# Dense half of a graph layer in pieces of 6 nodes instead of 5, constant matmuls in TensorE's planned waits, and a new order

## The chip, the cores and the metric

One core of one Trainium2 chip runs the whole kernel. The metric is the device time of one execution in microseconds. The kernel before has a median of 617.01 us in three runs (615.98 to 622.16).

## The reference

```
def layer(x, src, dst, w):                       # x: 3125 x 256, 50000 edges sorted by dst
    agg = segment_sum(layernorm(x)[src] * w[:, None], dst, 3125)
    x = x + agg @ W.T + b
    y = layernorm(x)
    shared  = relu(relu(y @ sW1 + sb1) @ sW2 + sb2) @ sW3 + sb3
    experts = [relu(relu(y @ eW1[e] + eb1[e]) @ eW2[e] + eb2[e]) @ eW3[e] + eb3[e] for e in range(4)]
    gates = softmax(y @ gW + gb)                 # the two best of 4, softmax over these two
    return x + shared + sum(topw[k] * experts[topi[k]] for k in range(2))
```

All is fp32. About 16 edges end in each node.

## The kernel before, in words

The product with W is drawn ahead of the sum over edges: layernorm(x) @ W^T is made once for 25 tiles of 128 nodes, kept in `xn_all` and stored as a table in memory. What follows adds up weighted rows of that table by destination, and runs the two-layer network with four experts over the sums. Nodes are worked off in 14 units of up to 256 nodes.

The gathered part has the nodes 0 to 2367, the units G0 to G10. Their 300 chunks of 128 edges make 26 batches of 12 (6 in the last two). GpSimd (POOL) fetches the 128 rows of a chunk by an indirect DMA, raw rows of x for the batches 0 to 2 (L804, 36 of them, since the table is not there yet), rows of the table for the others (L820, 264). The rows go into a ring of three batches, `rows`, so POOL may begin the gathers of batch b + 3 when TensorE (PE) has used batch b; it waits for that at each third of a batch, four gathers. VectorE (DVE) makes a mask of weights for the batch, `select` (L1550, L1554), and a matrix of places, `place` (L1562). PE multiplies mask and rows into `window_ps` (`select_batch`, L1117), ScalarE (ACT) copies the result to `windows` (L923), and PE adds the windows to a unit's sum (`merge`, L1153). Raw batches also need the mean and variance of their rows (`row_statistics` on DVE, L1492 and L1496, 24 instructions a batch), a deviation (ACT, L857), a division into the weights (`row_shifts`, L1502 and L1506), and, behind the window, a transpose on PE (`turn_raw`, L1127), a copy (L928), the product with W (`multiply_raw`, L1134) and a copy (L933).

The dense part has the last 757 nodes, the units D0, D1 and D2. Here a piece is `WIN` = 5 consecutive nodes with at most 128 edges, whose records SP loads (L714). DVE splits the records of a block of 16 pieces (nine small instructions, L1570 to L1592), and makes for each piece a one-hot matrix of the source's tile and the node, `high_node` (L1605, 128 x 125). ACT makes the one-hot matrix of the source within its tile, `low_1h`, by an Abs for each piece (L895) and one Relu for a group of `GROUP` = 4 pieces (L899). PE multiplies the two (`build_group`, L1171) into one of two banks, and ACT copies the group into `dense` (`copy_built`, L942). When all groups of a unit are there, PE multiplies `dense` by the 25 tiles of `xn_all` (`multiply`, L1182). Three groups of one-hots are held at a time.

Behind either sum each unit goes through residual (DVE, L1630 to L1638), layernorm (L950, L1644, L1649), transposes, gate logits and layer 1 in three parts (L1204, L1218), layers 2 and 3, and on DVE the ranks of its gates (L1675 on), their mix (L1724 to L1748), and the output sum (L1772).

The order of the instructions on PE, ACT, DVE and SP is not written by hand: `schedule()` places one step after another, with an estimated cost and the times at which its inputs are due. Among the steps that can start at about the same time the smallest rank goes first (`RANKS`, `BUILD_RANKS`, `MULT_RANKS`), and units are opened in `UNIT_ORDER`, at most four at a time. The order is fixed when the kernel is built, and each engine works off its own list in that order. A general path for other inputs stands behind a flag; these inputs take the path described, before and after the change.

```
k >= BANKS: wait s_build_copied         # build_group: two groups back must be copied
k >= RING:  wait s_built, k - RING + 1  # one-hots: three groups back must be built
b >= RING:  wait s_used[slot], b // RING  # POOL: the gathers of b overwrite b - 3
```

## Time and profile before

| | |
|---|---|
| median of 3 runs | 617.01 us (615.98 to 622.16) |
| the profiled execution | 619.03 us, its span 617.3 us |
| mean granted TensorE clock in it | 0.826 |
| gathers on POOL | 264 of the table, 36 raw |
| groups of the dense part | 39, of 153 pieces |

The profiled execution is one more run, with the profiler on. Times in its rows count from the start of the span. PE is TensorE's matmul, PEld its weight load, DVE VectorE, ACT ScalarE, POOL GpSimd, SP SyncE. In a row of a timeline the first number is the start, the second the busy time of the row's instructions together, and the bracket tells how long the engine had idled ahead of it and what released it; "remote" is a release that the profile can't put down to an instruction, "issue" a time in which the engine waited for nothing that is shown. An fp32 matmul stands in the trace as two records. The granted clock is 1.00 at 2.4 GHz and 0.50 at 1.2 GHz.

### The profile page before, as it was taken

Reading aid. Unit: us, or ns where it says so; the run is one execution under the profiler, and the core shown is the slowest. Engines: PE = TensorE matmul, PEld = TensorE weight load, DVE = VectorE, ACT = ScalarE, POOL = GpSimd, SP = SyncE. Lnnn points to the kernel's source line nnn. Section 1 sums busy time; section 2 is a strip of 40 time slices with the busy share of each in tenths; the row PEclk is TensorE's granted clock in tenths of the full one; section 3 lists DMA queues with packets and bytes.
Section 4 is the critical chain, followed back from the end, with each engine's and each line's share of the span. In section 5 each row is a group of like instructions: output and inputs, shape, how many; then the busy total and the mean of one; then the engine's idle time right before and its main releaser. Section 6 shows DMA issues by size and latency. Waiting matters only on the chain.

```text
span 617.3 us, 7803 instructions
## 1 busy us (share of the span) xinstructions
PE 418.0 (68%) x2385; PEld 313.8 (51%) x2385; DVE 238.0 (39%) x992; ACT 215.8 (35%) x516; POOL 290.2 (47%) x312
## 2 busy tenths in 40 slices
PE   6207963242767585667869787488676959569896
PEld 5105752122654454446648666376465736446564
DVE  5411875151416223344443233335125401444352
ACT  3103684103631121156852122466302311143452
POOL 7771054466251551626465573472667346644000
PEclk9565986675886886969969897896998979799996
DMA  8632373333230332314122322221333223323000
GB/s 264 210 112 67 104 225 96 77 88 86 46 94 18 95 70 53 78 27 119 53 86 78 111 87 63 72 87 52 87 101 105 67 68 100 89 61 90 22 18 17
DMA packets 51206, 53.14 MB, mean 86 GB/s; under 512 B 29518, under 2 KB 41306, under 8 KB 51162
## 3 DMA queue, kind: packets, MB, share of 16 engines
q0 software_dynamic: 14400, 39.34, 21.7%
q1 hardware_dynamic: 32794, 9.73, 6.8%
q10 hardware_dynamic: 3968, 3.54, 1.7%
q8 instruction: 21, 0.34, 0.2%
q14 instruction: 23, 0.19, 0.1%
HBM read 46.10 MB, written 6.48 MB: 85 GB/s over the span
## 4 chain that ended last, share of the span: by engine, by line
another core or an unknown queue 34%; PE 33%; issue 11%; DVE 10%; ACT 10%; DMA 1%; ACTq 0%; DVEq 0%
PE hid_ps L1218 7%; PE window_ps L1117 5%; PE agg_ps L1182 4%; ACT low_1h L895 3%; PE tok_ps L1267 3%; ACT h L977 2%; PE hid_ps L1227 2%; DVE high_node L1605 2%; PE tok_ps L1265 2%; PE hid_ps L1231 2%; PE agg_ps L1171 1%; PE build_ps L1171 1%; DVE row_stats L1492 1%; PE mid_ps L1204 1%
## 5 line engine op out<-in xcount | busy, mean ns | idle before, releaser
L820 POOL DMA_INDIRECT rows<-normalised_rows,src_all x264 | 252.8, 957 | 268.0 <-PE window_ps L1117 150.1
L1182 PE MATMUL agg_ps<-xn_all,dense 128*128 128x256 f32 (+1 forms) x300 | 77.0, 403 | 7.2 <-issue 6.5
L1182 PEld LDWEIGHTS agg_ps<-xn_all,dense 128*128 128x128 f32 (+1 forms) x300 | 58.8, 201 | 18.4 <-issue 8.9
L1218 PE MATMUL hid_ps<-xt,ew_sb 128*128 128x256 f32 (+3 forms) x224 | 53.6, 388 | 16.1 <-ACT h L977 9.3
L1605 DVE TENSOR_SCALAR high_node<-iota,hn_f,kept_w 128x125 f32<-128x125 f32 x153 | 42.0, 350 | 56.0 <-remote 27.6
L1117 PE MATMUL window_ps<-rows,select 128*32 128x256 f32 x600 | 51.1, 432 | 17.8 <-DVE select L1554 11.9
L977 ACT ACTIVATE h<-hid_ps,b_sb 128x256 f32<-128x256 f32 (+3 forms) x84 | 32.8, 443 | 86.1 <-remote 60.1
L1218 PEld LDWEIGHTS hid_ps<-xt,ew_sb 128*128 128x128 f32 x224 | 42.0, 209 | 24.6 <-ACT h L977 9.9
L895 ACT ACTIVATE low_1h<-iota,lo_f 128x128 f32<-128x128 f32 x153 | 48.5, 394 | 0.4 <-ACT xn_all L881 0.4
L1171 PE MATMUL build_ps<-high_node,low_1h 128*128 128x125 f32 x154 | 25.7, 318 | 27.7 <-issue 24.3
L1117 PEld LDWEIGHTS window_ps<-rows,select 128*32 128x32 f32 x600 | 20.6, 121 | 41.7 <-issue 21.0
L804 POOL DMA_INDIRECT rows<-in_x,src_first x36 | 35.0, 972 | 11.0 <-issue 10.7
L1171 PEld LDWEIGHTS build_ps<-high_node,low_1h 128*128 128x128 f32 x154 | 22.7, 225 | 32.7 <-issue 29.5
L1171 PE MATMUL agg_ps<-high_node,low_1h 128*128 128x125 f32 x152 | 26.2, 326 | 19.1 <-issue 7.9
L1227 PE MATMUL hid_ps<-h,sw_sb 128*128 128x256 f32 (+3 forms) x56 | 17.4, 442 | 30.0 <-ACT h L977 29.4
L1171 PEld LDWEIGHTS agg_ps<-high_node,low_1h 128*128 128x128 f32 x152 | 23.5, 233 | 23.8 <-issue 13.0
L1062 PE MATMUL agg_ps<-gnn_wt_sb,h 128*128 128x256 f32 x60 | 18.0, 452 | 19.4 <-issue 17.0
L923 ACT ACTIVATE windows<-window_ps 128x256 f32<-128x256 f32 (+1 forms) x26 | 9.9, 379 | 57.6 <-PE window_ps L1117 35.9
L1218 PE MATMUL hid_ps<-xt,sw_sb 128*128 128x256 f32 (+3 forms) x112 | 29.0, 402 | 1.4 <-issue 1.2
L1227 PEld LDWEIGHTS hid_ps<-h,sw_sb 128*128 128x128 f32 x56 | 10.9, 226 | 35.3 <-ACT h L977 31.7
L1267 PE MATMUL tok_ps<-ew_sb,h 128*128 128x256 f32 (+2 forms) x100 | 27.5, 400 | 0.0
L1153 PE MATMUL agg_ps<-windows,place 128*128 128x256 f32 (+1 forms) x100 | 25.8, 404 | 0.3 <-ACT windows L923 0.2
(171 smaller groups left out, 605.4 us busy)
## 6 DMA issues: line engine op xcount, KB each, us to landing
rows<-normalised_rows,src_all POOLq DMA_INDIRECT x264
x_sb<-in_x SPq DMA_DIRECT2D x6, 512.0 KB
normalised_rows<-xn_all ACTq DMA_DIRECT2D x6, 512.0 KB
out<-y SPq DMA_DIRECT2D x10, 256.0 KB
records<-in_rec SPq DMA_DIRECT2D x156, 1.5 KB, 1.7
rows<-in_x,src_first POOLq DMA_INDIRECT x36
ew_sb<-in_ew SPq DMA_DIRECT2D x1, 512.0 KB
x_sb<-in_x SPq DMA_DIRECT2D x2, 256.0 KB
```

The lines of the kernel that those rows point to most:

```text
L804: pool.indirect_dma_start(rows[:, b * BATCH + pos, :], None, x[:, :], bass.IndirectOffsetOnAxis(ap=src_first[:, c:c + 1], axis=0)).then_in ...
L820: pool.indirect_dma_start(rows[:, b % RING * BATCH + pos, :], None, table[:, :], bass.IndirectOffsetOnAxis(ap=src_all[:, c:c + 1], axis=0) ...
L895: last = act.activation(low_1h[:, k % RING, j, :], iota[:, 0:P], ACT.Abs, scale=-1.0, bias=lo_f[:, at + j:at + j + 1])
L977: last = act.activation(u.h1[:, m, 0:tok], by_half(u.hid_ps[k % 2])[:, m % 2, 0:tok], ACT.Relu, bias=b1_sb[:, m:m + 1])
L1117: last = pe.matmul(window_ps[SLOT * g:SLOT * (g + 1), 0:D], select[:, b % RING, j, :], rows[:, b % RING * BATCH + pos, :], start=(i == 0), ...
L1153: last = pe.matmul(sums_of(unit)[:, t * D:(t + 1) * D], place[0:full, b % KEEP, at:at + P], windows[0:full, b % KEEP, :], start=(b == batc ...
L1171: last = pe.matmul(built_in(k)[:, j * width:(j + 1) * width], low_1h[:, k % RING, j, :], high_node[:, k % RING, j, :], start=True, stop=True)
L1182: last = pe.matmul(dense_ps[0:r, t * D:(t + 1) * D], dense[:, h, t * P:t * P + r], xn_all[:, h, :], start=(h == 0 and t == 0), stop=(h == ...
L1218: last = pe.matmul(by_half(u.hid_ps[b % 2])[:, m % 2, 0:tok], w, u.xt[:, k, 0:tok], start=(k == 0), stop=(k == KD - 1))
L1227: pe.matmul(u.hid_ps[1][:, 0:tok], sw2_sb[:, k, :], u.h1[:, k, 0:tok], start=(k == 0), stop=(k == KD - 1))
L1267: pe.matmul(o, u.h2[:, 1 + k, c], ew3_sb[:, k, :], start=False, stop=False)
L1605: last = dve.tensor_scalar(high_node[:, r, j, :], iota[:, 0:HI * WIN], hn_f[:, at:at + 1], kept_w[:, at:at + 1], ALU.is_equal, ALU.mult)
```

## The change

Pieces of the dense part have 6 nodes instead of 5. A unit's 256, 256 and 245 nodes make 43, 43 and 41 pieces (52, 52 and 49 before); groups have 3 pieces, so 15 + 15 + 14 = 44 groups take the place of 39, and blocks of 15 pieces are 9 instead of 12; 132 records are loaded instead of 156. A piece's product has 150 columns instead of 125, a group 450 (500 before). The numbers of the search for each piece's first edge follow (`STEPS_A`, `LOOK`, `PADDED`, the banded count).

The planner gets a new step, `fill`: where PE's predicted wait ahead of a step is over 0.7 us, it puts in n matmuls of 128 x 256 with two constants (`gnn_wt_sb` and `ident`), written to the half of `window_ps` that no one reads any more, with n = (wait - 0.25) / 0.44. A fill waits until the windows of all batches issued so far have been copied. There are 24 fills with 47 matmuls: 14 matmuls between batches 0 and 1, 2 behind batch 3, 12 in the batches 10 to 14, and 19 later. The planner no longer charges for a slow clock, and has new costs for the dense steps. The ranks are new throughout, three units are open at a time instead of four, and D1 is opened ahead of G3 and G4.

```diff
-WIN = 5
+WIN = 6
-GROUP = 4
-BLOCK = 16
-STEPS_A, STEPS_B, LOOK = 7, 8, 12
+GROUP = 3
+BLOCK = 15
+STEPS_A, STEPS_B, LOOK = 6, 8, 13
-PADDED = 408
+PADDED = 412
...
-UNIT_ORDER = "G0 G1 G2 D0 G3 G4 D1 G5 G6 D2 G7 G8 G9 G10"
-RANKS = {"open": 4, "near": 0.05, "behind": 1.0, "dve_behind": 0.23, "act_behind": 0.2,
+UNIT_ORDER = "G0 G1 G2 D0 D1 G3 G4 G5 G6 D2 G7 G8 G9 G10"
+RANKS = {"open": 3, "near": 0.05, "behind": 0.13, "dve_behind": 0.37, "act_behind": 1.15,
...
-COLD_AFTER, COLD = 1.9, 3.5
+FILL_FROM, FILL_US, FILL_LEFT = 0.7, 0.44, 0.25
...
-        if engine == "pe":
-            if begin - free["pe"] > COLD_AFTER:
-                cold = begin + COLD
-            took += min(took, max(0.0, cold - begin) / 2)
+        if engine == "pe" and begin - free["pe"] > FILL_FROM:
+            order["pe"].append(("fill", nxt["batch"], int((begin - free["pe"] - FILL_LEFT) / FILL_US)))
...
+            def fill(batches, n):
+                pe.wait_ge(s_begin, len(DENSE))
+                if batches:
+                    pe.wait_ge(s_windows, batches)
+                for _ in range(n):
+                    pe.matmul(window_ps[:, D:2 * D], ident[:, :], gnn_wt_sb[:, 0, :], start=True, stop=True)
...
-                                 [list(cols.ap[0]), [STEPS_A * 0 + 5, STEPS_A], [0, STEPS_B], [1, LOOK]])
+                                 [list(cols.ap[0]), [WIN * STEPS_B // STEP, STEPS_A], [0, STEPS_B], [1, LOOK]])
...
-                    scalar=float(P * 5),
+                    scalar=float(P * (WIN * STEPS_B // STEP)),
```

Lines from L1271 on have moved by 7 to 9. Three places of the order follow.

VectorE ahead of the mask of batch 1, before. `high_node` are one-hots of groups, `row_w` the weights of raw batch 1, `select` the mask of batch 1, `row_stats` and `row_mv` the statistics of raw batch 2:

```order
L1605 TENSOR_SCALAR high_node<-iota,hn_f,kept_w 128x125 x8
L1502 RECIPROCAL row_rstd<-row_std 128x12
L1506 TENSOR_TENSOR row_w<-w_all,row_rstd 128x12
L1605 TENSOR_SCALAR high_node<-iota,hn_f,kept_w 128x125 x4
L1550 TENSOR_TENSOR select<-slots,rel 128x384
L1554 TENSOR_TENSOR select<-select,row_w 128x384
L1492 BN_STATS row_stats<-rows 128x6 x12
L1496 BN_AGGR row_mv<-row_stats 128x2 x12
L1562 TENSOR_SCALAR place<-iota,posn 128x256
```

The same place now:

```order
L1614 TENSOR_SCALAR high_node<-iota,hn_f,kept_w 128x150 x9
L1511 RECIPROCAL row_rstd<-row_std 128x12
L1515 TENSOR_TENSOR row_w<-w_all,row_rstd 128x12
L1501 BN_STATS row_stats<-rows 128x6 x12
L1505 BN_AGGR row_mv<-row_stats 128x2 x12
L1559 TENSOR_TENSOR select<-slots,rel 128x384
L1563 TENSOR_TENSOR select<-select,row_w 128x384
L1571 TENSOR_SCALAR place<-iota,posn 128x256
```

The statistics of batch 2 have moved from behind the mask of batch 1 to ahead of it.

PE between batches 1 and 2, before. The first rows are groups that come behind batch 1; the transpose and the product of `windows` and `raw_t` are those of raw batch 1; the `select` row is batch 2, the `place` row the merge of G0:

```order
L1171 MATMUL agg_ps<-high_node,low_1h 128x125 x4
L1171 MATMUL build_ps<-high_node,low_1h 128x125 x4
L1127 MATMUL tok_ps<-ident,windows 128x128 x2
L1171 MATMUL agg_ps<-high_node,low_1h 128x125 x4
L1134 MATMUL tok_ps<-gnn_wt_sb,raw_t 128x256 x2
L1117 MATMUL window_ps<-rows,select 32x256 x12
L1153 MATMUL agg_ps<-windows,place 128x256 x2
```

PE around batches 1 and 2 now. The first `select` row is batch 1, the product with `raw_t` is that of raw batch 0, the second `select` row is batch 2, and the transpose is that of raw batch 1:

```order
L1171 MATMUL build_ps<-high_node,low_1h 128x150 x3
L1276 MATMUL window_ps<-gnn_wt_sb,ident 128x256 x6
L1117 MATMUL window_ps<-rows,select 32x256 x12
L1171 MATMUL agg_ps<-high_node,low_1h 128x150 x3
L1134 MATMUL tok_ps<-gnn_wt_sb,raw_t 128x256 x2
L1117 MATMUL window_ps<-rows,select 32x256 x12
L1127 MATMUL tok_ps<-ident,windows 128x128 x2
```

Batch 2 has moved ahead of the transpose and the product of raw batch 1; six fills stand directly ahead of batch 1.

VectorE between the batches 4 and 5, before. The rows with `x1_1` end the norm of G1, whose residual stands just above; nine rows split a block of records; the last row is the first of the ranks of G0's gates, on which batch 5 depends by way of PE's list:

```order
L1644 RECIPROCAL rstd_1<-std_1 128x2
L1649 TENSOR_SCALAR xn<-x1_1,mv_1,rstd_1 128x256 x2
L1570 TENSOR_SCALAR hi_i<-records 128x16
L1572 TENSOR_SCALAR lo_i<-records 128x16
L1574 CAST wn_f<-records 128x16
L1576 CAST hi_f<-hi_i 128x16
L1578 CAST lo_f<-lo_i 128x16
L1580 SCALAR_TENSOR_TENSOR wn_f<-wn_f,steps5 128x16
L1585 SCALAR_TENSOR_TENSOR after<-wn_f,records 128x16
L1589 SCALAR_TENSOR_TENSOR hn_f<-hi_f,wn_f 128x16
L1592 SCALAR_TENSOR_TENSOR kept_w<-wn_f,after 128x16
L1675 TENSOR_REDUCE total<-ex 128x1
```

The same place now. The rows up to `parts` end the mix of G0's gates; the rows from `x_sb` on are G1's bias, the place of batch 7, G1's residual and norm; `mix_t` is G0's turned gates:

```order
L1750 CAST parts<-mix 128x3x5
L1752 TENSOR_TENSOR mix_rest<-mix,parts 128x5
L1755 CAST parts<-mix_rest 128x3x5
L1757 TENSOR_TENSOR parts<-mix_rest,parts 128x3x5
L1626 TENSOR_TENSOR x_sb<-x_sb,gnn_b_sb 128x512
L1571 TENSOR_SCALAR place<-iota,posn 128x256
L1639 TENSOR_TENSOR x1_1<-agg_ps,x_sb 128x512
L1643 BN_STATS stats_1<-x1_1 128x6 x2
L1647 BN_AGGR mv_1<-stats_1 128x2 x2
L1766 COPY mix_t<-mid_ps 79x128
L1653 RECIPROCAL rstd_1<-std_1 128x2
L1658 TENSOR_SCALAR xn<-x1_1,mv_1,rstd_1 128x256 x2
```

The ranks and the mix of G0 have moved from behind G1's residual and norm to ahead of them.

## Rows read from the trace of the kernel before

**Rows 1.** The page: busy engines, and the chain by engine and line.

```profile
PE 418.0 (68%) x2385; PEld 313.8 (51%) x2385; DVE 238.0 (39%) x992; ACT 215.8 (35%) x516; POOL 290.2 (47%) x312
...
another core or an unknown queue 34%; PE 33%; issue 11%; DVE 10%; ACT 10%; DMA 1%; ACTq 0%; DVEq 0%
PE hid_ps L1218 7%; PE window_ps L1117 5%; PE agg_ps L1182 4%; ACT low_1h L895 3%; PE tok_ps L1267 3%; ACT h L977 2%; PE hid_ps L1227 2%; DVE high_node L1605 2%; PE tok_ps L1265 2%; PE hid_ps L1231 2%; PE agg_ps L1171 1%; PE build_ps L1171 1%; DVE row_stats L1492 1%; PE mid_ps L1204 1%
```

**Rows 2.** Groups by form, L820: count, busy us, mean ns, idle before.

```profile
L820 POOL DMA_INDIRECT rows<-normalised_rows,src_all x264 | 252.8, 957 | 268.0 <-PE window_ps L1117 150.1 <-issue 106.6 <-remote 11.3
```

**Rows 3.** Timeline of POOL: first gathers of bursts, and the last gather.

```profile
82.33 1.05 POOL L820 DMA_INDIRECT rows<-normalised_rows,src_all  x1 [33.17 <-issue]
...
124.74 0.94 POOL L820 DMA_INDIRECT rows<-normalised_rows,src_all  x1 [6.81 <-PE window_ps L1117]
...
166.98 0.94 POOL L820 DMA_INDIRECT rows<-normalised_rows,src_all  x1 [9.61 <-PE window_ps L1117]
...
197.07 0.94 POOL L820 DMA_INDIRECT rows<-normalised_rows,src_all  x1 [15.38 <-PE window_ps L1117]
...
220.48 0.94 POOL L820 DMA_INDIRECT rows<-normalised_rows,src_all  x1 [8.70 <-PE window_ps L1117]
...
568.99 0.95 POOL L820 DMA_INDIRECT rows<-normalised_rows,src_all  x1 [0.30 <-issue]
```

**Rows 4.** Timeline of DVE: the statistics of raw batch 1.

```profile
82.47 4.01 DVE L1492 BATCH_NORM_STATS2 row_stats<-rows 128x6 f32<-128x256 f32 x12
...
86.52 0.91 DVE L1496 BATCH_NORM_AGGREGATE row_mv<-row_stats 128x2 f32<-128x6 f32 x12
```

**Rows 5.** Timeline: batches 2 and 3 on PE, copy of batch 3.

```profile
123.35 2.79 PE L1117 MATMUL window_ps<-rows,select 128*32 128x256 f32 x24
...
127.42 1.50 PE L1117 MATMUL window_ps<-rows,select 128*32 128x256 f32 x24
...
147.53 0.38 ACT L923 ACTIVATE windows<-window_ps 128x256 f32<-128x256 f32 x1 [18.48 <-remote]
```

**Rows 6.** Timeline, batch 4 to 5: merge of G1, records, ranks, gates.

```profile
169.14 2.33 PE L1153 MATMUL agg_ps<-windows,place 128*128 128x256 f32 x10
...
184.01 0.35 DVE L1562 TENSOR_SCALAR place<-iota,posn 128x256 f32<-128x256 f32 x1 [11.03 <-remote]
...
187.25 0.17 DVE L1570 TENSOR_SCALAR hi_i<-records 128x16 int32<-128x16 int32 x1
...
188.16 0.15 DVE L1675 TENSOR_REDUCE total<-ex 128x1 f32<-128x4 f32 x1
...
193.40 0.33 PE L1240 MATMUL mid_ps<-ident_b,parts 128*79 128x128 bf16 x1 [4.42 <-DVE parts L1748]
```

**Rows 7.** Groups by form: the dense part.

```profile
L1182 PE MATMUL agg_ps<-xn_all,dense 128*128 128x256 f32 x250 | 68.4, 407 | 7.2 <-issue 6.5 <-ACT dense L942 0.5
...
L895 ACT ACTIVATE low_1h<-iota,lo_f 128x128 f32<-128x128 f32 x153 | 48.5, 394 | 0.4 <-ACT xn_all L881 0.4
...
L1605 DVE TENSOR_SCALAR high_node<-iota,hn_f,kept_w 128x125 f32<-128x125 f32 x153 | 42.0, 350 | 56.0 <-remote 27.6 <-PE build_ps L1171 19.4 <-PE agg_ps L1171 8.1
...
L1171 PE MATMUL agg_ps<-high_node,low_1h 128*128 128x125 f32 x152 | 26.2, 326 | 19.1 <-issue 7.9 <-ACT dense L942 7.5 <-ACT low_1h L899 2.4
...
L899 ACT ACTIVATE low_1h<-low_1h 128x512 f32<-128x512 f32 x38 | 23.9, 630 | 1.2
...
L942 ACT ACTIVATE dense<-build_ps 128x500 f32<-128x500 f32 x19 | 12.2, 641 | 26.1 <-remote 26.1
```

**Rows 8.** Windows, D1's builds: PE, PEld, DVE, ACT, POOL; then L1171 alone.

```profile
271.80:321.80 50.00, 38.86 (x265) 29.46 (x264) 24.47 (x94) 34.12 (x90) 26.79 (x28) 0.91 0.26 75
...
271.80:321.80 50.00, 17.00 (x112) 15.20 (x112) 0.91 0.26 75
```

**Rows 9.** Windows, L1117 alone, batches 0 and 1: PE, PEld, PEclk.

```profile
78.80:80.40 1.60, 1.50 (x24) 0.68 (x24) 1.00 0.94 315
101.80:104.60 2.80, 2.79 (x24) 0.99 (x24) 0.50 0.10 2
```

More of the change, by code:

```diff
@@ L80 @@
 N_CHECK = N_CHUNKS - CHECK0
-assert N_EDGES == N_NODES * P // STEP and max(WINDOWS) < THRESH
+assert N_EDGES == N_NODES * P // STEP and max(LOADED) <= THRESH and WIN * STEPS_B % STEP == 0
+assert BLOCK % GROUP == 0 and GROUP * HI * WIN <= 512
 def first_chunk(b):
@@ L145 @@
 STATS_BEHIND = 3
-UNIT_ORDER = "G0 G1 G2 D0 G3 G4 D1 G5 G6 D2 G7 G8 G9 G10"
-RANKS = {"open": 4, "near": 0.05, "behind": 1.0, "dve_behind": 0.23, "act_behind": 0.2,
-         "hurry": 8.6, "batch": 0.82, "rawturn": 1.05, "rawlin": -5.76, "merge": 3.16,
-         "windows": -3.12, "built": 1.56, "rowstd": 1.6, "rawxt": 5.57, "rawout": 2.29,
-         "low": 7.71, "select": 2.6, "select_late": 15.71, "place": 5.0, "records": 5.15,
-         "onehot": 6.14, "rowstats": -6.58, "rowshifts": -2.9}
-BUILD_RANKS = (0.05, -0.22, -14.06)
-MULT_RANKS = (22.93, 20.7, 20.28)
+UNIT_ORDER = "G0 G1 G2 D0 D1 G3 G4 G5 G6 D2 G7 G8 G9 G10"
+RANKS = {"open": 3, "near": 0.05, "behind": 0.13, "dve_behind": 0.37, "act_behind": 1.15,
+         "hurry": 13.3, "batch": 0.02, "rawturn": 6.61, "rawlin": -5.28, "merge": -0.32,
+         "windows": -4.45, "built": 0.83, "rowstd": 2.87, "rawxt": 15.22, "rawout": 3.14,
+         "low": 7.58, "select": 1.22, "select_late": 9.11, "place": 1.66, "records": 4.05,
+         "onehot": 4.51, "rowstats": -5.09, "rowshifts": -9.33}
+BUILD_RANKS = (1.96, 2.46, -22.7)
+MULT_RANKS = (4.38, 14.2, 30.73)
 GATHER_US = 1.262
-COLD_AFTER, COLD = 1.9, 3.5
+FILL_FROM, FILL_US, FILL_LEFT = 0.7, 0.44, 0.25
 TABLE_OF = {"std": "std", "rowstd": "std", "ex": "ex", "gex": "ex"}
@@ L169, in schedule @@
     order = {e: [] for e in free}
-    held, cold = "std", 0.0
+    held = "std"
     done, units, left = {("load", 0): 26.0, ("load", 1): 40.0, ("records", 0): 33.5, ("select", 0): 40.5, ("place", 0): 40.8}, [], {}
@@ L278, in fixed @@
                 offer(needs(at("onehot", k), at("low", k), at("built", k - BANKS) if k >= BANKS else 0.0,
-                            at("residual", DENSE[v - 1]) if v and k % BANKS else 0.0), BUILD_RANKS[v], ("build", k), .27 * min(GROUP, WINDOWS[v] - GROUPS[k][1] * GROUP))
+                            at("residual", DENSE[v - 1]) if v and k % BANKS else 0.0), BUILD_RANKS[v], ("build", k), .28 * min(GROUP, WINDOWS[v] - GROUPS[k][1] * GROUP))
             if nxt["mult"] < len(mults):
@@ L298, in fixed @@
                 offer(needs(at("build", i), at("mult", v - 1, HI - 1) if v and g == 0 else 0.0),
-                      RANKS["built"], ("built", i), 0.62)
+                      RANKS["built"], ("built", i), 0.58)
             i = nxt["low"]
@@ L302, in fixed @@
                 offer(needs(at("build", i - RING) if i >= RING else 0.0, at("records", block_of(*GROUPS[i]))),
-                      RANKS["low"], ("low", i), 1.93)
+                      RANKS["low"], ("low", i), 1.38)
             r = nxt["rowstd"]
@@ L330, in fixed @@
                 offer(needs(at("build", i - RING) if i >= RING else 0.0, at("records", block_of(*GROUPS[i]))),
-                      RANKS["onehot"], ("onehot", i), 0.85)
+                      RANKS["onehot"], ("onehot", i), 0.9)
             r = nxt["rowstats"]
@@ L1275, in _ @@
                         select_batch(q)
+                    elif name == "fill":
+                        fill(what, more[0])
                     elif name == "merge":
```

## The prediction

> **What bounds the kernel now.** I began with the page [rows 1]. No engine is full: PE is busy for 68% of the span. In the chain of work that ended last the largest share, 34%, has no engine's name, "another core or an unknown queue", and PE follows with 33%. The unnamed part is resolved by the waits and by POOL's timeline. POOL's 264 gathers of table rows are 0.957 us each with 0.30 us between them, so 1.254 us apiece; 150.1 us of POOL's idle time are waits for PE's use of a batch (the slot of the ring that the next gathers overwrite) [rows 2]. The first of these gathers begins at 82.33 and the last at 568.99 [rows 3]. The span is thus 82.3 us ahead of them, 264 x 1.254 = 331 us of gathers, some 157 us of POOL waiting and 47 us of tail: sum 617. The change leaves the number of gathers alone, so it earns time only where POOL's wait for PE gets shorter, or in the tail.
>
> One behaviour decides most of the rest. While a burst of gathers runs, what PE has finished is often seen late by the others, and it is seen in clusters, the last about 2.3 us after the burst has ended. PE did the select of batch 3 at 127.42 in 1.50 us; ScalarE copied its result at 147.53, after 18.48 us of waiting [rows 5]. The merge of G1 was over at about 171.5, in the burst that began at 166.98; VectorE's line that needs it started at 184.01 after 11.03 us "remote" [rows 3, 6]. I have no cause for it, only its size. The reader is to see that a burst is 12 x 1.254 = 15 us, and 15 + 2.3 = 17.3 us is the least interval between two bursts wherever a result of PE made in a burst is needed ahead of the next batch. The 30 us from 166.98 to 197.07 [rows 3] lie far above that: room.
>
> A sentence on a page: the Trainium skill, "SBUF — State Buffer", section Who interferes with whom, has DMA never contend with a compute engine, and PE never wait on anyone; these rows, 18.48 us between a PE result and its use in a burst, look otherwise, though they do not show where the result hung. By that rule earlier bursts would cost nobody anything (last rival).
>
> **The change, part by part.** Durations are from the profiled execution: 619.0 us, a span of 617.3 and 1.7 around it; it lies 2.0 above the median 617.0, and I take 2 off at the end.
>
> Dense part. 153 pieces in 39 groups become 127 in 44. ScalarE's Abs (L895) costs 48.5/153 = 0.317 a piece: 26 fewer, -8.2. Its Relu (L899) is 0.63 for 512 elements; for 384 it lies between 0.47 (in proportion) and 0.63, I take 0.52: 44 x 0.52 against 39 x 0.63, -1.7. The copy (L942) is 0.64 for 500 elements, for 450 between 0.58 and 0.64, I take 0.59: 44 x 0.59 against 39 x 0.64, +1.0. ScalarE -9 (bounds -12 and +3). VectorE's high_node (L1605) is 42.0/153 = 0.27 a piece for 125 columns; for 150 between 0.27 (no growth) and 0.33 (in proportion), I take 0.29: -5, bounds -7 and 0. The split of a block of records takes 188.16 - 187.25 = 0.9 [rows 6], 12 blocks become 9: -2.7. PE's build matmuls at 0.17 a record (26.2/152) are 306 x 0.17 = 52; for 150 columns 254 x 0.205 = 52: nothing [rows 7]. Records come in 24 fewer loads, on a queue that has no part in the chain. On the chain stand 3% of L895 (18 us) and 2% of L1605 (12 us) [rows 1]; of these go 17% and 13%, -3 and -1.6. Against it stand five more hand-overs of a group. In D1's stretch 14 groups (112 records of L1171) take 50 us, 3.57 a group [rows 8]; at that price five cost +17.8, at nothing if a smaller group is handed over in proportion sooner. I take +2.6, since the wait inside the hand-over is mostly ScalarE's, and that falls. Sum of the dense part -2; bounds -6 and +16.
>
> Fills. 24 places, 47 matmuls of 128x256 with a constant, into the unused half of window_ps. A matmul of this form in the dense product is 68.4/125 = 0.55 us (two records of 0.27) [rows 7]: 26 us if nothing hid them. Cover: 14 of them stand between the groups ahead of batch 1, where PE waits for VectorE anyway; 12 stand in the batches 10 to 14; the rest where the planner expects a wait. I charge nothing; bounds 0 and +20 for exposure, and a gain below. A fill also waits for ScalarE's copy of the last batch's windows, a wait that was not there. At batch 3 the two matmuls for that copy have B10, B11, the turn of G0 and all that follows up to batch 4 queued behind them; the copy was 18.48 us late there before. PE stood idle in that time before as well, so I charge it only in the bounds of that step (0 to +5).
>
> Clock. Batch 0's select at 78.8 took 1.50 us at a granted clock of 1.00, batch 1's at 101.8 took 2.79 at 0.50, after a PE that had mostly waited [rows 9]: the two levels, 2.4 and 1.2 GHz. The mean granted clock is 0.826 in the profiled run. The fills add activity in such places. The Trainium skill, "TensorE: Matmul & The Clock Gate", Part 1, calls throttled the default state, released by activity; by it the fills should raise the clock, and the two selects agree with the direction. I take 0 and leave the gain to a rival.
>
> Order, stage by stage (the fences of the change show it).
> 1. Batch 1. Before, its select mask (VectorE) follows row_shifts and one group, and the statistics of raw batch 2 come behind it. Now the statistics, 4.01 + 0.91 us [rows 4], stand ahead of the mask, and on PE seven groups and fourteen fills are ahead of the batch. 101.8 [rows 9] becomes about 106.7: +5 (bounds 0 and +8).
> 2. Batch 2. It was at 123.35, 1.4 us before its burst at 124.74, and POOL had waited 6.81 [rows 3, 5], since on PE it was queued behind the raw product of batch 1, which hung on a late transpose. Now it stands ahead of that transpose. It comes within the burst of batch 1, so that wait goes: its burst follows at once, and batch 3's gathers end near 153 in place of 157.4. So the +5 is more than given back.
> 3. Batch 4. 166.04 before, with a POOL wait of 9.61. The chain of G0 ahead of it starts some 8 us sooner, but carries one group and six matmuls (3.3 us) more. I take -3 (bounds -10 and +3).
> 4. Batch 5. Before, G0's ranks and mix on VectorE stood behind G1's residual, which the late merge held until 184.01; the ranks began at 188.16, their product reached PE at 193.40, and the batch came at 195.68 [rows 5, 6]. Now the ranks and the mix stand ahead of that residual; what still hangs on the late merge is the turn of G1 alone. 4.1 us of norm and records and 5.2 of ranks and mix go off that path, and the turn, 2 us, comes onto it: -7 (bounds -12 and 0). What is late next: the merge itself.
> 5. Batch 6. From 197.07 to 220.48 it is 23.4 us [rows 3]. Now G1's layer 2, its gates and their spread are ahead of it: +2 (bounds 0 and +8).
> 6. Later intervals: D1 is opened before G3, so its builds meet other neighbours; I have no row that gives a sign, and take 0 (bounds -10 and +10). The tail behind 568.99 is the same work: 0.
>
> Sum: -3 (steps 1 to 3) - 7 + 2 - 2 = -10: 609 in the profiled execution, **607** as the median.
>
> **Rivals.** A measurement of this kernel tells about 1% (6 us) from no change; that is the bound of my three classes.
>
> Slower, 627. The hand-overs set the dense part: 44 x 3.57 in place of 39 x 3.57, +17.8, with the -8 of the stages kept. It decides from the point where a group of three pieces still costs over 3.35 us in D1's stretch (at 3.57 x 39/44 = 3.16 nothing is lost). For it: PE's record of a build is 0.17 us, so a group of four is 1.4 us of PE in 3.57; the rest is waiting and other work, and that need not shrink with the group. Against it: ScalarE is busy for 34.12 of those 50 us [rows 8], the busiest beside PE (38.86), and gets 9 us less.
>
> No change, 617. What stages 2 and 4 gain is given back: bursts that follow one another closer leave fewer stretches in which PE's results are seen at once, and the later merges wait for the ends of bursts as before. For it: the 17.3 us, and that PE is busy for 39 of 50 us in the middle. Against it: many intervals there are above 20 us.
>
> Larger gain, 595. The clock. At a mean of 0.826 some 35% of the time is at the lower level; PE's part of the chain is 33% or 204 us, 71 of them slow, 35 to be gained at the most. A third of that is -12. Against it: most fills stand in only two stretches.
>
> The page's rule, 600. If lateness had nothing to do with gathers, POOL's earlier bursts would cost nothing, and the steps 3 and 4 would reach their bounds. The late rows fall with bursts, so this has little.
>
> **How the numbers follow.** Forecast 0.37 (its own range 599 to 613, of which 0.05 within 1%); larger gain 0.12; page's rule 0.03; no change 0.21; slower 0.27 (0.02 of it within 1%). Faster 0.32 + 0.12 + 0.03 = 0.47; within 1% 0.05 + 0.21 + 0.02 = 0.28; slower 0.25. The range goes from 588 (a larger gain with half of its price more) to 631 (the slower case with fills exposed by 4): outside it lie some 0.05 below and 0.12 above.
>
> **What would show it.** Right: batch 1's select near 107, the burst of batch 2 with no POOL wait in front, the ranks of G0 ahead of 184, batch 5 near 186; D1's stretch under 3.3 us a group; PE idle before the groups where fills stand. Wrong: POOL's waits for PE at 150 or more in sum; groups at 3.5 us or more; the select of batch 4 later than 166, or a fill that waits long with builds behind it.

## The result, and the profile after

The changed kernel took 629.49 us in the median of 10 runs (624.68 to 637.30), the kernel before 622.16 us in 10 runs on the same chips (615.98 to 627.92); the ratio is 1.0126, interval 1.0074 to 1.0178. It is slower by about 8 us; 607 was forecast. Single runs of one kernel spread by 1 to 4%, and the ratios leave out runs over 1.5% above their kernel's fastest, so for a kernel with a wide spread the ratio can lie below that of the means; both are given below where they differ. The profiled execution took 624.78 us, its span 622.9, the mean granted clock 0.832 (0.826 before).

The page of the changed kernel: the busy engines, and the groups of the gathers and of the fills (line, count, busy us and mean ns, idle before):

```profile
PE 436.0 (70%) x2427; PEld 331.9 (53%) x2427; DVE 231.0 (37%) x939; ACT 208.6 (33%) x502; POOL 287.9 (46%) x312
...
L820 POOL DMA_INDIRECT rows<-normalised_rows,src_all x264 | 251.0, 951 | 279.6 <-PE window_ps L1117 167.2
...
L1276 PE MATMUL window_ps<-gnn_wt_sb,ident 128*128 128x256 f32 x94 | 28.3, 428 | 6.4 <-ACT windows L923 6.4
```

PE is busy for 18 us more than before [rows 1]; the fills alone are 28.3 by the group's sum, so the rest of its work took some 10 less. POOL's waits for PE rose from 150.1 to 167.2 [rows 2], though the fills were to stand in waits; 150 or more was one of the signs named for being wrong. ScalarE lost 7 us, where 9 were worked out.

The first gathers of the bursts and the last gather, POOL's timeline of the changed kernel:

```profile
106.49 1.00 POOL L820 DMA_INDIRECT rows<-normalised_rows,src_all  x1 [11.92 <-PE window_ps L1117]
...
165.92 0.94 POOL L820 DMA_INDIRECT rows<-normalised_rows,src_all  x1 [9.93 <-PE window_ps L1117]
...
190.76 0.94 POOL L820 DMA_INDIRECT rows<-normalised_rows,src_all  x1 [10.15 <-PE window_ps L1117]
...
213.91 0.94 POOL L820 DMA_INDIRECT rows<-normalised_rows,src_all  x1 [8.42 <-PE window_ps L1117]
...
578.38 0.95 POOL L820 DMA_INDIRECT rows<-normalised_rows,src_all  x1 [0.30 <-issue]
```

Against [rows 3] the burst behind batch 4 comes at 165.92 in place of 166.98, the one behind batch 5 at 190.76 in place of 197.07, the next at 213.91 in place of 220.48. The stages went the way that was worked out: -1, -6 and -7 where -3, -10 and -8 were expected. The last gather is at 578.38 in place of 568.99: what was won is lost again and 9 us more, in the part for which the prediction had no row and no sign.

Ahead of batch 1, the changed kernel's timeline of PE, VectorE and ScalarE:

```profile
96.26 0.56 ACT L942 ACTIVATE dense<-agg_ps 128x450 f32<-128x450 f32 x1 [10.14 <-remote]
...
98.53 1.84 PE L1171 MATMUL agg_ps<-high_node,low_1h 128*128 128x150 f32 x6 [7.32 <-ACT low_1h L899]
...
100.16 1.06 PE L1276 MATMUL window_ps<-gnn_wt_sb,ident 128*128 128x256 f32 x2
...
101.01 1.71 PE L1171 MATMUL build_ps<-high_node,low_1h 128*128 128x150 f32 x6
...
102.51 3.10 PE L1276 MATMUL window_ps<-gnn_wt_sb,ident 128*128 128x256 f32 x12
...
102.84 0.56 DVE L1563 TENSOR_TENSOR select<-select,row_w 128x384 f32<-128x384 f32 x1
...
105.55 1.50 PE L1117 MATMUL window_ps<-rows,select 128*32 128x256 f32 x24
```

The mask of batch 1 is ready at 103.40. PE does fills until 105.55 and starts batch 1 with no idle time; POOL's burst at 106.49 waits for just that. The planner had expected a wait here, and there was one, but 7.32 us of it lay ahead of the groups at 98.53: ScalarE had waited 10.14 us for a result of PE until 96.26, and made the one-hots of that group only then. After it PE ran without a gap, and the fills lay on the path: they moved the start of batch 1 by 2.15 us, from 103.40 to 105.55. The batch itself then took 1.50 us, at a granted clock of 1.00; before it was 2.79 at 0.50 [rows 9].

Behind batch 3, the same timeline with ScalarE's copy of that batch's windows:

```profile
141.15 0.38 ACT L923 ACTIVATE windows<-window_ps 128x256 f32<-128x256 f32 x1 [4.17 <-remote]
...
141.67 2.05 PE L1276 MATMUL window_ps<-gnn_wt_sb,ident 128*128 128x256 f32 x4 [5.22 <-ACT windows L923]
143.51 1.71 PE L1171 MATMUL build_ps<-high_node,low_1h 128*128 128x150 f32 x6
```

Here the fill's new wait holds PE for 5.22 us, and the group behind it follows its 2.05 us without a gap.

### The profile page after: what moved, and what is told of

Its sections match the earlier page's. It is cut to its first block, busy times and chain, and to the rows that moved or that the text cites. A ratio compares the mean times of both kernels' runs of the same rounds, so it can differ in the third digit from the quotient of the medians.

```text
span 622.9 us, 7805 instructions
## 1 busy us (share of the span) xinstructions
PE 436.0 (70%) x2427; PEld 331.9 (53%) x2427; DVE 231.0 (37%) x939; ACT 208.6 (33%) x502; POOL 287.9 (46%) x312
## 4 chain that ended last, share of the span: by engine, by line
PE 36%; another core or an unknown queue 32%; ACT 13%; issue 10%; DVE 7%; DMA 1%; ACTq 0%; DVEq 0%
PE agg_ps L1182 7%; PE window_ps L1117 5%; PE hid_ps L1218 5%; ACT low_1h L895 3%; PE tok_ps L1267 3%; ACT h L977 3%; PE build_ps L1171 2%; PE agg_ps L1171 2%; PE tok_ps L1265 2%; PE window_ps L1276 2%; PE mid_ps L1204 1%; PE agg_ps L1153 1%; ACT low_1h L899 1%; PE hid_ps L1227 1%
## 5 line engine op out<-in xcount | busy, mean ns | idle before, releaser
L820 POOL DMA_INDIRECT rows<-normalised_rows,src_all x264 | 251.0, 951 | 279.6 <-PE window_ps L1117 167.2
L1182 PE MATMUL agg_ps<-xn_all,dense 128*128 128x256 f32 (+1 forms) x300 | 80.0, 418 | 4.6 <-ACT dense L942 4.6
L1614 DVE TENSOR_SCALAR high_node<-iota,hn_f,kept_w 128x150 f32<-128x150 f32 x127 | 37.6, 358 | 48.3 <-remote 36.6
L1117 PE MATMUL window_ps<-rows,select 128*32 128x256 f32 x600 | 45.8, 409 | 7.7 <-issue 5.9
L895 ACT ACTIVATE low_1h<-iota,lo_f 128x128 f32<-128x128 f32 x127 | 41.4, 392 | 0.4 <-ACT xn_all L881 0.4
L1171 PE MATMUL agg_ps<-high_node,low_1h 128*128 128x150 f32 x126 | 26.2, 355 | 21.1 <-ACT low_1h L899 8.6
L1171 PEld LDWEIGHTS agg_ps<-high_node,low_1h 128*128 128x128 f32 x126 | 23.1, 240 | 25.0 <-issue 22.5
L1171 PE MATMUL build_ps<-high_node,low_1h 128*128 128x150 f32 x128 | 25.4, 343 | 14.9 <-ACT dense L942 9.6
L1117 PEld LDWEIGHTS window_ps<-rows,select 128*32 128x32 f32 x600 | 19.6, 115 | 28.3 <-issue 18.3
L1559 DVE TENSOR_TENSOR select<-slots,rel 128x384 f32<-128x384 f32 (+1 forms) x26 | 14.1, 542 | 54.1 <-PE window_ps L1117 38.1
L1276 PE MATMUL window_ps<-gnn_wt_sb,ident 128*128 128x256 f32 x94 | 28.3, 428 | 6.4 <-ACT windows L923 6.4
L1171 PEld LDWEIGHTS build_ps<-high_node,low_1h 128*128 128x128 f32 x128 | 22.2, 229 | 19.1 <-issue 13.9
L1267 PE MATMUL tok_ps<-ew_sb,h 128*128 128x256 f32 (+2 forms) x100 | 30.3, 433 | 0.0
L1781 DVE TENSOR_TENSOR y<-tok_ps,x 128x512 f32<-128x512 f32 (+1 forms) x14 | 8.9, 635 | 55.1 <-PE tok_ps L1268 34.1
```

The source lines that it names most:

```text
L820: pool.indirect_dma_start(rows[:, b % RING * BATCH + pos, :], None, table[:, :], bass.IndirectOffsetOnAxis(ap=src_all[:, c:c + 1], axis=0) ...
L895: last = act.activation(low_1h[:, k % RING, j, :], iota[:, 0:P], ACT.Abs, scale=-1.0, bias=lo_f[:, at + j:at + j + 1])
L1117: last = pe.matmul(window_ps[SLOT * g:SLOT * (g + 1), 0:D], select[:, b % RING, j, :], rows[:, b % RING * BATCH + pos, :], start=(i == 0), ...
L1171: last = pe.matmul(built_in(k)[:, j * width:(j + 1) * width], low_1h[:, k % RING, j, :], high_node[:, k % RING, j, :], start=True, stop=True)
L1182: last = pe.matmul(dense_ps[0:r, t * D:(t + 1) * D], dense[:, h, t * P:t * P + r], xn_all[:, h, :], start=(h == 0 and t == 0), stop=(h == ...
L1267: pe.matmul(o, u.h2[:, 1 + k, c], ew3_sb[:, k, :], start=False, stop=False)
```

## The experiments

Four kernels take the change apart. The number that stands first is the ratio to the kernel before, with its interval. "Mean" is the mean time of all runs, given beside that of the kernel before on the same chip.

**1. No fills.**

```diff
-        if engine == "pe" and begin - free["pe"] > FILL_FROM:
-            order["pe"].append(("fill", nxt["batch"], int((begin - free["pe"] - FILL_LEFT) / FILL_US)))
```

> The changed kernel without its 47 constant matmuls; nothing else moves, the order of all other instructions is the same. Theory A (the loss comes from the new order of the later batches, the fills are hidden in waits): ratio to the kernel before stays at 1.01 to 1.02. Theory B (the fills are on the path: PE was busy with them for about 25 us in the changed kernel's trace, and their wait for the copy of the last windows holds back what is queued behind them): ratio falls to 0.97 to 1.00. Theory D (the fills keep the clock up): ratio rises to 1.02 to 1.05, and the mean granted clock falls below 0.82.

0.9884 (0.9811 to 0.9958); mean 619.5 against 621.4, 0.997. Without fills the changed kernel is no slower than the one before; theories A and D fall, theory B's range holds. Its trace shows batch 1 released by its mask at once:

```profile
102.59 2.79 PE L1115 MATMUL window_ps<-rows,select 128*32 128x256 f32 x24 [5.88 <-DVE select L1561]
```

**2. Fills alone**, added to the kernel before with its own planner (and `fill` itself on PE).

```diff
+        if engine == "pe" and begin - free["pe"] > FILL_FROM:
+            order["pe"].append(("fill", nxt["batch"], int((begin - free["pe"] - FILL_LEFT) / FILL_US)))
         if engine == "pe":
             if begin - free["pe"] > COLD_AFTER:
```

> The kernel before with the fill step alone, put where its own planner predicts a PE wait over 0.7 us; pieces, ranks and order as before. Theory A: ratio 0.995 to 1.005. Theory B: 1.02 to 1.04, with PE's idle time reduced by less than the time of the fills. Theory D (the clock): below 0.99, mean granted clock above 0.84.

1.0041 (0.998 to 1.0101), mean 623.5 against 621.4. These are 35 matmuls in other places; no price shows within the spread, and no gain by the clock either. Theory B's 1.02 to 1.04 does not hold in this order: what a fill costs depends on where it stands.

**3. Pieces alone**: the kernel before with the sizes of the change and the planner's costs for them.

```diff
-WIN = 5
+WIN = 6
-GROUP = 4
-BLOCK = 16
-STEPS_A, STEPS_B, LOOK = 7, 8, 12
+GROUP = 3
+BLOCK = 15
+STEPS_A, STEPS_B, LOOK = 6, 8, 13
-PADDED = 408
+PADDED = 412
```

> The kernel before with pieces of 6 nodes in groups of 3 (and the planner's costs of the dense steps that go with them); ranks, unit order and clock model as before, no fills. Theory A: 0.99 to 1.00 (the dense part's -2 us). Theory C (44 hand-overs of a group at 3.57 us in place of 39): 1.015 to 1.03, with D1's stretch at 3.4 us a group or more.

1.0046 (0.9976 to 1.0115), mean 627.1 against 621.4, 1.009. The mean speaks for 6 us, the interval holds everything from -1 to 7; open at this point.

**4. Order alone**: the changed kernel without the fill lines of run 1, with the sizes and costs of before, the diff of run 3 the other way round.

> The changed kernel's ranks, unit order and planner without clock model, on pieces of 5 in groups of 4, without fills. Theory A: 1.01 to 1.02, with the bursts up to batch 12 earlier than in the kernel before and those from batch 20 on later. Theory C: 0.98 to 1.00 (the stages 1 to 4 are earlier and nothing is lost later). The ranks were not made for these pieces, so a loss here alone does not settle A.

0.987 (0.9813 to 0.9927), mean 613.5: 8 us faster. Taken together by the means: order -8; new pieces on top of it +7 (the 18 executions of runs 1 and 5 have 620.2); fills +9; sum +8, and +8 was measured. By the ratios the same sum divides otherwise: the pieces are +1 to +4 us (0.9884 and 0.9939 against 0.987, inside the intervals), the fills +12 to +15.

**5. to 8. Which fills, and is it their wait?** Edits of the one place; run 6 is shown. Run 5 has `0 *` and no condition, run 7 the condition `10 <= nxt["batch"] <= 14`, run 8 `nxt["batch"] >= 20`.

```diff
-        if engine == "pe" and begin - free["pe"] > FILL_FROM:
-            order["pe"].append(("fill", nxt["batch"], int((begin - free["pe"] - FILL_LEFT) / FILL_US)))
+        if engine == "pe" and begin - free["pe"] > FILL_FROM and nxt["batch"] <= 4:
+            order["pe"].append(("fill", nxt["batch"], 3 * int((begin - free["pe"] - FILL_LEFT) / FILL_US)))
```

> The changed kernel with its 24 fills kept as waits for the copy of the last windows, but without a matmul in any of them. Theory M (the loss of 15 us that the fills bring is their matmuls, run in places where PE was not waiting after all): ratio 0.985 to 0.993, as without fills. Theory W (the loss is the new wait, above all at batch 3, where groups and the turn of G0 are queued behind it): 1.005 to 1.015.

0.9939 (0.9886 to 0.9993), mean 620.6 against 621.6: as without fills, within the intervals. Theory W falls; the price is the matmuls.

> The changed kernel with fills up to batch 4 alone, three times as many of them: 48 matmuls. In the changed kernel's trace fills of 4.2 us ahead of batch 1 and of 2.0 us behind batch 3 have no idle time behind them; the others up to there have 4 to 7 us. Theory M: three times 4.2 to 6.2 us on top of 0.988, so 1.008 to 1.018. If what is lost early is taken up by POOL's later waits: 0.988 to 0.998.

1.0257 (1.0193 to 1.032), mean 634.8: 14 us above runs 1 and 5, more than the 1.008 to 1.018 of theory M. The trace shows PE in fills for 7.93 us directly ahead of batch 1, which follows without a gap 10 us later than in the changed kernel:

```profile
107.46 7.93 PE L1276 MATMUL window_ps<-gnn_wt_sb,ident 128*128 128x256 f32 x36
115.33 1.50 PE L1117 MATMUL window_ps<-rows,select 128*32 128x256 f32 x24
```

> The changed kernel with the fills at the batches 10 to 14 alone, three times as many: 36 matmuls. In the changed kernel's trace 3.0 us of them have no idle time behind them, 3.5 us have 4 us. Theory M: three times 3.0, and 1.6 of the rest, on top of 0.988: 1.003 to 1.010. Taken up by later waits: 0.988 to 0.996.

The runs spread too far for a ratio (607.9 to 632.2); mean 621.9 against 621.6, standard deviation 9 us. It decides nothing below 7 us.

> The changed kernel with the fills from batch 20 on alone, three times as many: 57 matmuls, 15 of them in the last interval. In the changed kernel's trace 6.8 us of them have no idle time behind them. Theory M: three times 6.8 on top of 0.988: 1.018 to 1.025. Theory D (the fills keep the clock up in the tail and so give back what they take): 0.985 to 0.998, mean granted clock above 0.84.

1.008 (1.0029 to 1.0131), mean 625.5: 5 us above runs 1 and 5, of a threefold dose, so less than a third of what theory M gave; the clock was 0.838. If the price goes up in proportion to the dose, the early fills cost 5 and the late ones 2 of the 9 us; where part of a single dose is hidden in a wait they cost less. The division is not shown.

**9. to 11. The hand-overs of a group.** Run 9 is run 4 with `GROUP = 3`, `BLOCK = 15`: 53 groups of the old pieces. (A hand-over is the way of a group from the one-hots of VectorE and ScalarE through PE to ScalarE's copy.) Runs 10 and 11 hold four groups of one-hots instead of three (`HOLD` = 4; run 10 on run 1, run 11 on run 9), on ScalarE and in the planner as in the lines shown for VectorE.

```diff
-GROUP = 4
-BLOCK = 16
+GROUP = 3
+BLOCK = 15
...
-                if k >= RING:
-                    dve.wait_ge(s_built, k - RING + 1)
+                if k >= HOLD:
+                    dve.wait_ge(s_built, k - HOLD + 1)
```

> The new order without fills on pieces of 5 nodes, in groups of 3 instead of 4: 53 groups, the same 153 pieces, smaller Relus and copies. The runs so far: new order and old pieces 613.5 us in the mean, new order and new pieces without fill matmuls 620.2 (18 runs), old order and new pieces 627.1 against 621.5; so the pieces seem to cost 6 us on either order. Theory H (it is the number of hand-overs: five more groups, 1.3 us each): 14 more groups cost 18 us here, mean 626 to 636, ratio 1.01 to 1.02. Theory K (it is how the planner's list happens to fall, not the hand-overs): mean 610 to 621, ratio 0.98 to 1.0.

1.0318 (1.0228 to 1.0408), mean ratio 1.024, on a chip where all was some 2% slower. Against run 4 that is by the means 3.6% or 23 us for 14 groups, 1.6 us each: more than theory H's 1.01 to 1.02, and against theory K's range. But the planner also made another list for it. D1's builds begin at 174.8 in its trace, at 267.6 in that of run 4, so how much of the 23 us is hand-overs is not shown.

> The changed kernel without fills, with four groups of one-hots held at a time instead of three (the gathers' ring stays at three, the planner knows it). Theory H: VectorE and ScalarE need not wait for PE's last build, the hand-over gets cheaper, mean 610 to 616 against 620.2. Theory K: within 3 us of 620, or off in either direction by the order alone.

The runs spread too far for a ratio; ratio of the means 1.007 +- 0.012. Not faster: against theory H as stated, or undecided.

> The 53 groups of 3 pieces of 5 nodes with the new order and without fills, four groups of one-hots held. Theory H: below the same with three held by at least 6 us. Theory K: no more than 3 us apart from it.

1.0155 (1.0058 to 1.0252): 1.6% below run 9 (by the means 1.2%), as theory H has it.

**12. A pause in the gathers.** On run 4, behind each four gathers:

```diff
+                        for _ in range(12):
+                            pool.iota(pause[:, :], pattern=[[1, HALF]], base=0, channel_multiplier=0,
+                                      allow_small_or_imprecise_dtypes=True).then_inc(s_pause, 1)
+                            paused += 1
+                            pool.wait_ge(s_pause, paused)
```

> The new order on old pieces without fills, with a pause of GpSimd of about 3 us behind each four gathers (12 small instructions that write an unused tile, each waited for). Theory L (a PE result made while gathers run is seen late because of the gathers): in the trace the longest wait for a PE result falls from 18 us to under 9, since gathers pause every 8 us, and fewer results are late; the time moves between -20 us (results earlier) and +10 us (each batch's gathers take 9 us more, which eats most of POOL's waits of 6 to 7 us a batch). Theory N (the lateness has nothing to do with the gathers): results come as late as before, and the time goes up by 20 to 60 us.

1.0721 (1.0617 to 1.0824). Slower than theory L allowed, since PE now waits for gathers, but the late results are gone, which theory N did not allow. Waits of the changed kernel, and then of this one (us in total, times, longest us):

```profile
ACT h L977 <- remote: 51.7, 9, 12.6
...
ACT dense L942 <- remote: 45.0, 12, 10.9
...
DVE high_node L1614 <- remote: 36.6, 7, 8.1
```

```profile
PE window_ps L1123 <- DMA rows<-normalised_rows,src_all: 188.0, 22, 11.4
...
ACT h L993 <- remote: 4.0, 1, 4.0
```

The copies of `dense` and the one-hots have no "remote" wait any more. Theory L holds for the lateness: it hangs on the gathers. The trace of the kernel before says so too. From 78 us on, 146 of PE's recorded signals fall into a burst of gathers or at most 2.4 us behind it, and 88 of them came over 0.3 us late; of the other 99 none did. The sum of all "remote" waits from 80 us on, over all engines, from this view of each kernel's trace (sum, times, longest), with runs that follow; the time is what the pause adds to four gathers:

```
kernel before                          270 us   52   18.5
changed kernel                         306      61   16.7
run 4, no pause                        265      51   16.2
run 12, 3.2 us behind each four          8       4    4.0
run 13, 1 us, old pieces               110      27   14.5
run 14, 1 us, new pieces                65      31    8.1
run 16, 0.2 us, old pieces             316      63   17.7
run 17, 1 us, the whole change          46      25    7.1
run 18, 1 us, the kernel before         97      37   10.6
```

**13. to 16. A short pause**, with `range(3)` on the orders of runs 4, 1 and 9, and `range(1)` on that of run 4:

```diff
-                        for _ in range(12):
+                        for _ in range(3):
```

The question left was whether the 6 to 7 us of the pieces are hand-overs as such, or hand-overs made dear by late results.

> New order, old pieces, no fills, and a pause of GpSimd of about 1 us (3 small instructions) behind each four gathers; without the pause the ratio of means was 0.987. With a pause of 3.4 us the lateness of PE's results fell from 96 late ones (up to 19 us) to 16 (up to 2.1 us), but gathers took 25 us a batch and set the time. Here a batch takes 18 us of GpSimd. If 1 us is enough to let PE's results through: late results under 30 in number, ratio 0.95 to 0.99. If it is not: as many late as without, and ratio 1.00 to 1.03.

0.8427 (0.8385 to 0.8468), mean 521.7 us against 619.9. Far beyond what was expected: 98 us. Results still come late, and not much fewer of them: 78 of PE's 247 signals by over 0.3 us, 100 of 278 in run 4, where under 30 had been expected. But each is less late, and the sum is less than half, as the table shows.

> New order, new pieces, no fills, the same pause. Theory H-late (the 6 us that the pieces cost are five more hand-overs, dear because PE's results are seen late in bursts): within 3 us of the run with old pieces and the same pause. Theory H-plain (hand-overs cost this much without any lateness): 6 us above it.

0.834 (0.8293 to 0.8386), mean 515.9: 6 us below the old pieces with the same pause. The price of the pieces is gone and more: neither theory has it so, H-plain least.

> New order, old pieces in groups of 3 (53 groups), no fills, the same pause. Without the pause this was 3.4 to 3.6 per cent above the 39 groups (by means, over each one's kernel before). Theory H-late: that difference falls below 1.5 per cent. Theory H-plain: it stays above 2.5.

0.8562 (0.8511 to 0.8613): 1.6% or 9 us above the 39 groups, where it was 23 us without the pause. It lies between the two bounds, close to H-late's.

> New order, old pieces, no fills, a pause of only about 0.5 us (1 small instruction) behind each four gathers. If the pause need not be long: late results under 40, ratio 0.95 to 0.98, the fastest of all kernels. If 0.5 us lets nothing through: lateness as without, ratio 0.99 to 1.01.

0.9543 (0.9449 to 0.9636). Four gathers take 5.2 us here in place of 5.0. With these 0.2 us the results stay as late as without a pause in the table, and 17 us are won on run 4 by the means all the same, so the "remote" waits do not tell all. Most of the gain lies between 0.2 and 1 us.

POOL's timeline of run 14, and its waits:

```profile
203.80 0.96 POOL L821 DMA_INDIRECT rows<-normalised_rows,src_all  x1 [0.51 <-POOL pause L826]
...
207.57 0.95 POOL L821 DMA_INDIRECT rows<-normalised_rows,src_all  x1 [0.30 <-issue]
208.52 0.74 POOL L826 IOTA pause<- 128x64 f32 x3
209.77 0.96 POOL L821 DMA_INDIRECT rows<-normalised_rows,src_all  x1 [0.51 <-issue]
```

```profile
POOL rows L821 <- issue: 118.3, 242, 31.9
...
PE window_ps L1123 <- DMA rows<-normalised_rows,src_all: 23.0, 7, 6.5
```

Four gathers take 5.97 us in place of 5.02, and POOL never waits for PE; that was 150.1 us before [rows 2]. The gathers with their pauses now set the time.

**17. and 18. The pause in the changed kernel whole, and in the kernel before**, `range(3)` as in run 13. Does the fills' price hang on late results too, and the order's gain?

> The changed kernel whole, fills included, with the pause of 1 us behind each four gathers. Without fills and with the pause it was 0.834. If the fills cost 9 us because PE waits in other places than planned while results are late, they now mostly lie in real waits: 0.825 to 0.842, mean granted clock above 0.89. If they are simply on the path: 0.849 or more (9 us).

0.8286 (0.8256 to 0.8316), median 513.18 us, the fastest of all that ran; the clock is 0.92. With fills it is not slower than without (0.834, another chip).

```profile
PE 406.3 (80%) x2427; PEld 312.1 (61%) x2427; DVE 232.2 (46%) x939; ACT 208.5 (41%) x502; POOL 331.7 (65%) x519
```

> The kernel before with the pause of 1 us behind each four gathers. New order on old pieces was 0.843 with the pause. If the new order's gain of 8 us is largely that it steps around late results: 0.838 to 0.848. If it is a gain of its own: 0.855 or more.

0.8321 (0.8268 to 0.8374), mean 518.3: the new order on old pieces (521.7, on another chip) has no gain left with the pause. The whole change is then 1% faster by the means (513.4 against 518.3); by the ratios it is 0.4%, and the intervals overlap.

What runs 13 to 18 can say has a limit. These are the last gathers of runs 13, 14, 15, 17 and 18, from POOL's timeline of each:

```profile
484.65 1.11 POOL L821 DMA_INDIRECT rows<-normalised_rows,src_all  x1 [0.30 <-issue]
...
483.86 0.94 POOL L821 DMA_INDIRECT rows<-normalised_rows,src_all  x1 [0.30 <-issue]
...
485.28 0.94 POOL L821 DMA_INDIRECT rows<-normalised_rows,src_all  x1 [0.30 <-issue]
...
482.22 0.95 POOL L823 DMA_INDIRECT rows<-normalised_rows,src_all  x1 [0.30 <-issue]
...
487.11 1.08 POOL L823 DMA_INDIRECT rows<-normalised_rows,src_all  x1 [0.30 <-issue]
```

With the pause of 1 us no gather of theirs shows a wait for PE, and the last gather comes within 5 us of the same time, whatever the order, the pieces and the fills. The five differ in what is left behind it, from 26.7 us (run 17) to 44.9 (run 15). A price or a gain ahead of the last gather is hidden there by the gathers themselves, whether or not results are late. So these runs show that the prices of fills and pieces and the gain of the order are gone with the pause; that late results had made them is argued, not shown.

## Why the prediction was wrong

**The step that failed first: "I charge nothing" for the fills.** They cost 9 us by the means and 12 to 15 by the ratios, of the 26 that were their price uncovered. The cover named was PE's waiting ahead of batch 1. The wait exists, but most of it came earlier, ahead of the groups, where a result of PE was seen late; what the planner had put behind it then ran without gaps, fills included. Experiments 1, 5 and 6 show that the matmuls are the price: no fills 0.9884, waits alone 0.9939, early fills threefold 1.0257. The bound of +20 held it; the value taken did not. My worry was the fill's wait. It was there, 5.22 us at batch 3, where PE in run 1 built two groups, but run 5, which keeps all these waits, shows no price beyond the intervals.

**The step mis-sized: the dense part at -2.** The busy times came out near what was worked out (Abs -7.1 for -8.2, high_node -4.4 for -5, build matmuls 51.6 against 52). The hand-overs were taken at +2.6 for five groups; by the means the pieces cost +6 to +7 in all, so some 11, a little over 2 us a group, if all of it is hand-overs. That is the rival for "slower, 627", at over half of its price. By the ratios the pieces cost +1 to +4 in all. D1's stretch gave the sign named for it, 3.5 us a group or more: in the changed kernel 15 groups take from 246.9 to 313.7 us, 4.45 each. But it is not a sign of the pieces alone, as in run 4, with old pieces, it was 4.26. With the pause the same pieces are 6 us faster; whether a hand-over is dear because a result of PE is seen late stays open, for the reason given behind run 18.

**The order, -8: met in sum, in part by luck.** Run 4 gave 8 us. But in its trace the burst behind batch 5 is at 188.88, 8.2 us earlier than before where 10 were worked out, the one behind batch 6 at 218.47, 2.0 earlier where 8 were worked out, and the last gather at 556.40, 12.6 earlier, in the part where I took 0:

```profile
218.47 0.94 POOL L818 DMA_INDIRECT rows<-normalised_rows,src_all  x1 [14.82 <-PE window_ps L1115]
...
556.40 0.95 POOL L818 DMA_INDIRECT rows<-normalised_rows,src_all  x1 [0.30 <-issue]
```

Batch 1 at 105.55, where 106.7 was worked out, is luck too: 5 us were charged to the statistics, and without fills it came at 102.59 in run 1, within 1 us of before. Rightly foreseen were the ranks of G0 ahead of 184 (168.76) and the burst of batch 2 close behind that of batch 1 (0.95 us between). The gain of the order is gone with the pause (runs 13 and 18). The +9 us that the last gather lost on top came with the fills and the pieces, which I had not put there.

**Late results: there, and far larger than I took them for.** I used them as a fact with a size, and only to move terms of 2 to 7 us. With the pause the kernel before falls by 103 us. I took the lateness as given, because the change does not touch it, and so gave no thought to the fact that a planned wait of PE is only as sure as the moment at which a result is seen.

**The rule that I set aside.** The Trainium skill, "SBUF — State Buffer", Who interferes with whom, says that a DMA never contends with a compute engine and that PE never waits on anyone. It says so of the ports of the memory, and what the gathers and PE's results share is not shown by any run here. Read as a rule for time, as in my last rival, it does not hold in this kernel: runs 4 and 13 differ in a pause between gathers alone and are 613.5 and 521.7 us.

**The clock.** Fills as such brought the mean granted clock from 0.826 to 0.832. They gave 1.3 us back at batch 1, and no gain shows in the whole. With the pause the clock was 0.89, with pause and fills 0.92; PE was busy for 77% and 80% of the span there, 68% before. That agrees in direction with the Trainium skill, "TensorE: Matmul & The Clock Gate", Part 1, where activity releases the throttle.

**Two figures that do not come out of their own terms.** The upper bound of ScalarE's sum is -2 (-8.2, +3.1 and +3.2) and not +3. And with the -8 of the stages kept, groups at 3.35 us give 617; the time leaves the class of no change only from about 3.5. Neither moves the forecast.

**Open:** how the 9 us of the fills divide between early, middle and late. (Run 7 did not decide. In the profiled executions the gathers behind batch 1 begin 2.5 us later than in run 1, the last gather 5.9.) Why 0.2 us of pause win 17 us and 1 us 92. Whether a pause in between is better still, since at 1 us the gathers set the time, or one at other places: the raw gathers of the first 49 us have no pause in any run, and PE's signals came up to 16.3 us late there.

## What to carry to other kernels

Work put into a wait is free only if the wait is where the plan says it is: look in the trace at the row behind the filler, and if it starts without idle time, the filler is on the path. When a profile shows waits for "remote" that end in clusters, ask first what would make the results come in time, before weighing what a change does around them; a pause of 1 us, put into the suspected queue, is an experiment of a few lines. A change that is 1% slower beside such a stall need not be slower once it is gone (here 513.4 against 518.3 us in the means), so measure it again. And when an engine has come to set the time, as POOL here, a price that vanishes on another engine may only be hidden.

## What the runs showed of the hardware

While GpSimd issues indirect gathers one behind the other (0.95 us each, 0.30 between), a result of TensorE can be seen by the other engines up to 18.9 us late. In the trace of the kernel before, matching each recorded signal with the end of the work that sends it, 96 of PE's 273 came over 0.3 us late, none of ScalarE's 221 and 9 of VectorE's 494. With 1 us more behind each four gathers, spent on small instructions, "remote" waits fell from 270 us to 97 in the kernel before, and the kernel from 621 to 518 us, though the gathers themselves then take longer. With 0.2 us more (run 16) it went to 597 only; with 3.2 us the lateness was all but gone, but four gathers took 8.2 us and the kernel 678 (on a chip where the kernel before took 637). By what way a gather delays a signal of TensorE is not shown.
